# Layer 1's self-attention on one Trainium2 core: later PSUM evacuation, later inversions, four fp32 weight buffers

## The edit

The copies of outputs and sums of step s-1 out of PSUM come after the third unit of the next step's exponentials instead of after the second. Each inversion of step s's sums comes in step s+2, after the items of its fourth unit (8-unit steps) or second unit (4-unit steps), instead of at the end of step s+1; for the last two steps it comes at the very end. The fp32 weights have four buffers in place of three. These fill the scratch region, so the two buffers of sums lie in v_all, the fp32 values, which nothing reads once their fp16 parts are made. Calls without split keep their inversions where they were, and FULL and LAG act only with split.

```diff
--- before.py
+++ after.py
@@ -760,7 +760,7 @@
     SR = P // 4
     SLOTS = 5 if split else 4 if pairs else 3
     LAG = 2 if split else 0
-    FULL = 3
+    FULL = 4
 
     def by_dve(n):
 
@@ -787,7 +787,9 @@
 
     y_full = [16 * sum(parts_of(j) for j in range(s % KEEP, s + 1, KEEP)) for s in range(S)]
     join = [sum(parts_of(j) == 2 for j in range(s)) for s in range(S + 1)]
-    invert_after = [[s for s in range(S) if s + INV < S and plan.first_unit[s + INV + 1] - 1 == n] for n in range(U)]
+    turn_over = LAG + 1
+    at_unit = [plan.first_unit[s + 2] + (3 if len(steps[s + 2].units) > 2 * GQ - 1 else 1) if split and s + 2 < S else plan.first_unit[s + INV + 1] - 1 if s + INV < S and not split else U for s in range(S)]
+    invert_after = [[s for s in range(S) if at_unit[s] == n] for n in range(U)]
     paired = not own_sums and G == 4
     in_reduce = plan.key_rows == P
     adds = [0]
@@ -809,7 +811,7 @@
         mh, ml = ph.sb("mh", [G * GQ, LEAD, P], F16), ph.sb("ml", [G * GQ, LEAD, P], F16)
         o_raw = ph.sb("o_raw", [P, RAW, QC])
         both = ph.sb("both", [P, G, QC]) if paired else None
-        sums = None if own_sums else scratch[:, in_scratch:in_scratch + 2 * QC].rearrange("p (i q) -> p i q", q=QC) if split else ph.sb("sums", [P, 2, QC])
+        sums = None if own_sums else v_all[:].rearrange("p t f -> p (t f)")[:, 0:2 * QC].rearrange("p (i q) -> p i q", q=QC) if split else ph.sb("sums", [P, 2, QC])
         ones = None if own_sums else ph.sb("ones", [P, SR], F16 if split else F32)
         y_col, r_col = ph.sb("y_col", [P, 2, KEEP, YC]), ph.sb("r_col", [P, KEEP, YC])
         r_parts = ph.sb("r_parts", [P, 2, KEEP, YC], F16)
@@ -1142,7 +1144,7 @@
                 for n, (s, u) in enumerate(units):
                     w = QC - u.off
                     if split:
-                        if n - plan.first_unit[s] == LAG and s:
+                        if n - plan.first_unit[s] == turn_over and s:
                             evacuate(s - 1)
                         if n >= SLOTS:
                             act.wait_ge(s_["values"], n - SLOTS + 1)
@@ -1236,8 +1238,9 @@
                         dve.tensor_tensor(ph_lo[:, n % SLOTS, :, 0:w], probs[:, n % FULL, :, 0:w], ph_hi[:, n % SLOTS, :, 0:w], ALU.subtract).then_inc(s_["low_dve"], 1)
                     for s in invert_after[n]:
                         invert(s)
-                for s in range(max(S - INV, 0), S):
-                    invert(s)
+                for s in range(S):
+                    if at_unit[s] == U:
+                        invert(s)
                 for a in rest:
                     item(a)
 
```

## The program it belongs to

```python
B, T, C = x.shape
H, Hkv, D = (N_HEAD, N_KV_HEAD, HEAD_DIM)          # 16, 4, 64
q = (x @ Wq).reshape(B, T, H, D).transpose(0, 2, 1, 3)
k = (x @ Wk).reshape(B, T, Hkv, D).transpose(0, 2, 1, 3)
v = (x @ Wv).reshape(B, T, Hkv, D).transpose(0, 2, 1, 3)
...
q = _apply_rope(q, cos, sin)
k = _apply_rope(k, cos, sin)
att = jnp.einsum('bhtd,bhsd->bhts', q, k) / math.sqrt(D)
att = jnp.where(mask, att, -jnp.inf)
att = jax.nn.softmax(att, axis=-1)
y = jnp.einsum('bhts,bhsd->bhtd', att, v)
...
x = _layernorm(x + _L1_attn_ref(x, L1_attn_Wq, L1_attn_Wk, L1_attn_Wv, L1_attn_Wo), axis=-1)
```

## Where the time went without the edit

| what | value |
|---|---|
| time before, median of 3 runs | 3548.32 us (3546.62 to 3554.97) |
| the profiled execution: its time, its span | 3562.32 us, 3560.5 us |
| TensorE matmul (PE) busy in the span | 2658.6 us, 75% |
| VectorE (DVE) busy | 1768.2 us, 50% |
| ScalarE (ACT) busy | 1263.8 us, 35% |
| GpSimd (POOL) busy | 971.4 us, 27% |
| layer 1's attention (tiles named l1a) | from about 1236 to 1726 us of the span |

### Profiler output for the unedited kernel

How to read it: one execution, slowest core, us unless ns; L and a number is a source line. 1 busy time by engine, 2 the same in 40 slices (tenths; PEclk the granted TensorE clock), 3 DMA queues, 4 the chain that set the end, 5 groups by cost and what they waited for, 6 DMA issues and landing times. The chain is left out here.

```text
span 3560.5 us, 41284 instructions
## 1 busy us (share of the span) xinstructions
PE 2658.6 (75%) x14234; PEld 1504.4 (42%) x14234; DVE 1768.2 (50%) x4802; ACT 1263.8 (35%) x2524; POOL 971.4 (27%) x738
## 2 busy tenths in 40 slices
PE   6888875786736688878756697877767888678696
PEld 3323325564513233333532564554532233446475
DVE  4576645344758555555235485234325766433413
ACT  4234441342411266666214001223213445345421
POOL 1145550235355466656223000001011001012100
PEclk9989997997967799999878698987887999789898
DMA  2221102500544311111012000110003121110122
GB/s 102 78 47 39 39 2 76 199 22 13 161 118 95 100 42 40 32 41 29 13 54 38 14 18 36 71 31 9 5 24 73 26 26 14 44 57 1 55 95 71
DMA packets 177133, 182.48 MB, mean 51 GB/s; under 512 B 55262, under 2 KB 143663, under 8 KB 176163
## 3 DMA queue, kind: packets, MB, share of 16 engines
q1 hardware_dynamic: 167523, 167.35, 16.4%
q0 software_dynamic: 9408, 12.56, 2.3%
HBM read 121.68 MB, written 61.59 MB: 51 GB/s over the span
## 5 line engine op out<-in xcount | busy, mean ns | idle before, releaser
L916 POOL TENSOR_TENSOR l1a_p_lo<-res,l1a_p_hi 128x1024 f16<-128x1024 f32 x192 | 311.8, 1643 | 180.0 <-ACT res L1157 180.0
L1166 ACT ACTIVATE l3a_probs<-ps 128x1024 f32<-128x1024 f32 (+1 forms) x192 | 148.8, 809 | 175.0 <-PE ps L1020 137.1
L1166 ACT ACTIVATE l0a_probs<-ps 128x1024 f32<-128x1024 f32 (+1 forms) x192 | 145.6, 810 | 179.2 <-PE ps L1020 104.7
L1156 ACT ACTIVATE l1a_p_hi<-ps 128x1024 f16<-128x1024 f32 x192 | 157.8, 822 | 112.0 <-PE ps L1020 82.6
L1017 PE MATMUL ps<-l1a_qs,l1a_ks 128*128 128x512 f16 (+3 forms) x768 | 167.5, 332 | 32.2 <-ACT res L1157 32.2
L986 PE MATMUL ps<-l1a_ks,l1a_qs 128*128 128x512 f16 (+3 forms) x384 | 121.6, 345 | 66.2 <-DVE l1a_nmax L1191 35.3
L1188 DVE CUSTOM_DVE_ANT_0 l1a_masked<-ps,l1a_wide_mask 128x128 bf16<-128x128 f32 (+3 forms) x256 | 118.0, 489 | 102.7 <-PE ps L986 100.4
L941 POOL TENSOR_TENSOR l0a_both<-l0a_probs 128x768 f32<-128x768 f32 (+2 forms) x96 | 154.6, 1633 | 47.1 <-PE ps L1058 46.9
L1157 ACT ACTIVATE res<-ps 128x1024 f32<-128x1024 f32 x192 | 158.1, 824 | 0.0
L1020 PE MATMUL ps<-mask_t,ident_b 128*128 128x128 bf16 x768 | 156.0, 224 | 0.0
L986 PE MATMUL ps<-l3a_ks,l3a_qs 126*128 126x512 f16 (+3 forms) x384 | 126.1, 363 | 38.1 <-DVE l3a_nmax L1188 22.1
(11 more groups left out here) (702 smaller groups left out, 6324.4 us busy)
## 6 DMA issues: line engine op xcount, KB each, us to landing
f_w<-in_L_ffn_w_dram SPq DMA_DIRECT2D x16, 1024.0 KB, 7.4
f_slots<-x0a_zeros SPq DMA_DIRECT2D x32, 256.0 KB, 4.8
f_xe<-f_slots SPq DMA_DIRECT2D x32, 256.0 KB, 3.2
f_ys<-f_y SPq DMA_DIRECT2D x32, 256.0 KB
l1a_qs<-l_q_h SPq DMA_DIRECT2D x64, 128.0 KB
d_wall<-in_L_ffn_W_dram SPq DMA_DIRECT2D x3, 2112.0 KB, 16.6
l0a_qs<-l_q_h SPq DMA_DIRECT2D x32, 128.0 KB
l0a_ks<-l_k_h SPq DMA_DIRECT2D x16, 256.0 KB
```

The lines of the kernel that those rows point to most:

```text
L916: pool.tensor_tensor(ph_lo[:, n % SLOTS, :, 0:w], probs[:, n % FULL, :, 0:w], ph_hi[:, n % SLOTS, :, 0:w], ALU.subtract).then_inc(s_["low_ ...
L1156: act.activation(ph_hi[:, n % SLOTS, :, 0:w], SB[n % 2][:, :, 0:w], ACT.Exp)
L1166: act.activation(probs[0:KR, n % SLOTS, 2 * pr:2 * pr + 2, 0:w], SB[x % 2][:, :, 0:w], ACT.Exp).then_inc(s_["exps"], 1)
```

## Measured

Run time went up by 0.91%.

The changed kernel took 3586.57 us (median of 4 runs, 3584.58 to 3594.06) against 3551.64 us for the kernel before (4 runs, 3546.62 to 3561.55): a ratio of 1.0091, 95% interval 1.0066 to 1.0117. It is slower by some 0.9%, where 3504 us was forecast. In the profiled executions the span grew from 3560.5 to 3584.7 us. GpSimd's first and last subtraction (p_lo) started 485.4 us apart before (1236.6 to 1722.0) and 519.2 us apart after (1236.5 to 1755.7): 33.8 us more, so the loss lies inside the changed attention. The stages in front of it took the same time, and those behind it 1826.2 us instead of 1836.0, so that the span grew by less.

A forecast was written before the change was run, and what follows sets the result against it. TensorE was taken to bound the stage, busy 399.39 of 490.00 us. Two waits, 32.2 + 34.2 = 66 us, were the upper bound; two thirds, 44 us, were kept, giving 3504 us, range 3484 to 3530.

The forecast's parts named there:

- TensorE bounds the stage, and its gaps are what counts: Attention stage of 490.00 us: TensorE busy 399.39 us, so closing some of its roughly 91 us of gaps decides the gain.
- The later copies close the scores' wait for ScalarE (32.2 us): Step starts: copying outputs and sums one unit later finds data nearly complete, removing about one 1 us gap per step.
- The later inversions end VectorE's wait for the column of sums, and with it TensorE's 34.2 us: Row maxima queue behind VectorE's inversion: most of VectorE's 38.6 us and TensorE's 34.2 us in 16 gaps should go.
- No work is added, so the moved inversion costs what it cost: Whole change: no work is added, and keeping the sums elsewhere costs nothing; no time was set aside for it.
- The clock was taken as a constant: TensorE in the attention stage: its clock was given as already at 0.99, with no change of it forecast.
- The fourth buffer and the place of the sums are off the path: fp32 weights: the fourth buffer can only remove ScalarE's 11.7 us for GpSimd, off the path; sums elsewhere cost nothing.
- Two thirds of the 66 us stay, 44 us, since part of the gaps reopens behind ScalarE and GpSimd: Attention gaps: of the 66 us upper bound 44 us is kept, as ScalarE and GpSimd come close to TensorE's need.
- The 1.8 us for a full unit on GpSimd: Full units: ScalarE and GpSimd take about 1.8 us each, read from five on GpSimd in 9.02 us.
- The way in which it could end slower: Later copies hold up next step's values and totals: 1.2 us in 31 steps loses 37 us, giving 3560 us; chance 0.03.

## Review

### Why the prediction was wrong

The main cause: the inversions were moved from the end of a step, where GpSimd was mostly idle, to the middle of the next one, where in the 8-unit steps it runs several subtractions in a row. There two of VectorE's small instructions on 128x8 numbers (tensor_scalar, scalar_tensor_tensor) each stand until a subtraction of GpSimd has ended: 1.79 and 1.56 us instead of 0.17 in each of 14 steps. The row maxima queue behind them, TensorE stops for about 3.6 us, and its clock falls: behind one such gap it ran at 1.2 GHz for more than 5 us. With nothing changed but the inversion's instructions, to reductions and the reciprocal with a single SBUF input each, the changed kernel took 3515.62 us instead of 3586.57, 1.05% less than the kernel before (0.9895, 0.9867 to 0.9923) instead of 0.91% more. With nothing but the inversions moved in the kernel before it took 3592.62 us, 1.11% more than it.

Step by step:

- **TensorE bounds the stage, and its gaps are what counts: right.** It was busy 399.39 us of the stretch before, which ends at 1724.5 us and is 488.5 us long; the loss came through its gaps and its clock.
- **The later copies close the scores' wait for ScalarE (32.2 us): right.** It fell to 2.2 us, and ScalarE's own standing before the copies from 75.9 to 2.5 us. With only the inversions put back to their old place the changed kernel took 3541.36 us, 0.44% less than before (0.9956, 0.9941 to 0.9972).
- **The later inversions end VectorE's wait for the column of sums, and with it TensorE's 34.2 us: right on that wait.** They fell from 38.6 to 7.9 us and from 34.2 to 9.1 us.
- **No work is added, so the moved inversion costs what it cost: this is the step that failed.** The instructions were the same, but their duration hung on what GpSimd did at that time. The two took 46 us more in all (29.5 + 33.1 us after, 7.1 + 9.1 before), and TensorE's wait for the masked maxima behind them rose from 15.8 to 59.9 us. This is 44 us, and a wait for the same maxima at the matmul that turns them, which did not occur before, is 17.3 us more. Together the 61 us are more than the 55 us by which the two waits above shrank: TensorE was idle 89 us of the stretch before (488.5 - 399.39) and 96 us after (522.5 - 426.47). A sign of it stood in the trace of before, in another instruction of the inversion: a join (the addition of two columns of 128x8 numbers) took 1.18 us there, where 17 of the 32 took 0.15 us, and it ended with GpSimd's subtraction, at 1427.39 against 1427.37 us:

```profile
1425.25 2.12 POOL L916 TENSOR_TENSOR l1a_p_lo<-res,l1a_p_hi 128x1024 f16<-128x1024 f32 x1 [1.44 <-ACT res L1157]
```

- **The clock was taken as a constant: wrong as well.** It fell from 0.99 to 0.92 in the stretch. TensorE's busy time for the same matmuls rose by 27 us (399.4 to 426.5 us), which with the 7 us of idle time makes the 34 us that the stretch got longer. Against the changed kernel with the single-input instructions the stretch is 80 us longer (522.5 against 442.5 us; 71 us in the kernel's time, as its other stages differ too), of which 47 us are idle time (96.0 against 49.1 us) and 33 us busy time (426.5 against 393.4 us, clock 1.00). The clock's share follows from the gaps and is not a second cause: where they were taken away the clock came back. How long it stays down after a gap is open: with only the inversions moved the same 14 gaps gave a clock of 0.95, and not 0.92. The Trainium skill, page "TensorE: Matmul & The Clock Gate", section "What's actually happening", says that the engine's default is the throttled clock and that activity releases it; the trace agrees, with 1.00 granted while TensorE worked, 0.50 before its stand of 3.59 us was over, and 1.00 again after it had worked on.
- **The fourth buffer and the place of the sums are off the path: right.** With the single-input instructions, three buffers and the sums in their old place gave 0.9883 of the kernel before, four buffers and the new place 0.9895, with overlapping intervals. The fourth buffer did not even shorten ScalarE's wait for GpSimd: 18.3 us with four, 13.1 us with three.
- **Two thirds of the 66 us stay, 44 us, since part of the gaps reopens behind ScalarE and GpSimd: the size fits the change without the failed step, but by luck.** The changed kernel with the single-input instructions took 41 us less than the kernel before (3556.7 and 3515.62 us). Yet TensorE waited only 2.1 us for ScalarE's exponentials there and 0.2 us for GpSimd. What was lost of the 66 us was 9.1 + 2.1 us that stayed of the two waits, and 15 us of new waits for the masked maxima, among which the inversion now stands (20.3 + 10.5 us against 15.8). That leaves 40 us, as TensorE's idle time has it (89.1 and 49.1 us). The 1.8 us for a full unit on GpSimd was misread as well: the row of five subtractions merges three sizes, and a full one took 2.13 us:

```profile
L916 POOL TENSOR_TENSOR l1a_p_lo<-res,l1a_p_hi 128x1024 f16<-128x1024 f32 x96 | 202.9, 2127 | 136.2 <-ACT res L1157 136.2
```

- **The way in which it could end slower was the wrong one.** It named the next step's values held up by the later copies; a wait of values or totals for these copies shows nowhere among the waits after the change. The kernel of before with only the inversion's instructions changed to single-input ones was not surely faster (0.9985, 0.9966 to 1.0004), so the loss is not a slow instruction as such but where it stands.

### What to carry to other kernels

Before moving a small VectorE instruction, look what GpSimd does at its new time: with two SBUF inputs, or as a tensor_scalar, it may stand until GpSimd's running instruction ends (here 1.6 to 1.8 us for eight numbers a partition), and everything in its queue stands with it. Where such an instruction has to lie beside a busy GpSimd, write it as a reduction with one SBUF input (here some 27 us for all inversions, against 37 us in the kernel before and 79 us in the changed one). And price a gap of TensorE by what follows as well: of the 80 us by which the two stretches differ here, 33 were longer busy time at a lower clock.

### What was not expected of the hardware

- VectorE's tensor_scalar and scalar_tensor_tensor on 128x8 numbers ended 0.02 to 0.03 us after the GpSimd subtraction that was running when they began (1282.75 and 1284.34 against 1282.72 and 1284.32 us, and so in all 45 such cases), while the reciprocal took 0.20 us in all 32 cases and the reductions 0.16 to 0.17 us.
- GpSimd's total did not grow with it by more than 0.4%: its 192 subtractions took 311.75 us before and 312.85 us after.
- One gap of 3.59 us was followed by 1.2 GHz for more than 5 us of busy time. In the kernel before, whose gaps behind VectorE averaged 2.1 us (34.2 us in 16), the clock fell only four times in the stretch. In the changed kernel with only the inversions put back, gaps of 2.6 us on average (40.9 us in 16, up to 5.1) were enough for a clock of 0.95.
